# Constant products in TensorE's waits, and two preparations moved, in a four-block network kernel

**Profile.** The page is one execution under the profiler, slowest core; times in us unless marked ns, Lnnn a source line. Parts: engine busy times, 40 slices in busy tenths (PEclk is TensorE's granted clock), DMA queues, the critical chain, the costliest instruction groups (busy, mean ns, idle before and its releaser), DMA issues.

```text
span 716.7 us, 11369 instructions
## 1 busy us (share of the span) xinstructions
PE 600.3 (84%) x3322; PEld 386.1 (54%) x3322; DVE 450.4 (63%) x1323; ACT 366.1 (51%) x777; POOL 261.0 (36%) x349
## 2 busy tenths in 40 slices
PE   5778594658999999999978897898999999994384
PEld 3565233556555555555546676796455454463252
DVE  5543897877777787777775477475333333438566
ACT  3223495175534444444435454355667677535385
POOL 6400745160454443543453000170333333335153
PEclk9975896555999999999988899976999999995596
DMA  4800000111625252433401000020422322100001
GB/s 107 155 6 1 2 0 1 29 32 38 146 59 123 62 113 64 107 70 86 90 0 38 1 0 1 1 50 1 125 59 59 87 61 59 30 2 0 0 2 59
DMA packets 24529, 34.57 MB, mean 48 GB/s; under 512 B 10984, under 2 KB 20224, under 8 KB 22368
## 3 DMA queue, kind: packets, MB, share of 16 engines
q1 hardware_dynamic: 24480, 33.95, 20.5%
HBM read 32.50 MB, written 1.44 MB: 47 GB/s over the span
## 4 chain that ended last, share of the span: by engine, by line
PE 63%; DVE 22%; ACT 6%; issue 4%; POOL 3%; DVEq 1%; DMA 0%; ACTq 0%; POOLq 0%
PE ps L1779 14%; PE ps L2344 9%; PE ps L2360 8%; PE ps L1799 6%; DVE ST L484 3%; PE ps L2464 2%; PE ps L601 2%; PE ps L776 2%; PE ps L1375 1%; PE ps L1566 1%; PE ps L2737 1%; PE ps L2082 1%; PE ps L2060 1%; PE ps L2072 1%; DVE tk L1090 1%
## 5 line engine op out<-in xcount | busy, mean ns | idle before, releaser
L1477 POOL TENSOR_TENSOR out_acc<-out_acc,tok_tmp 128x512 f32<-128x512 f32 x80 | 103.7, 1297 | 215.3 <-DVE tok_tmp L1694 117.3
L1779 PE MATMUL ps<-tokT,w 128*128 128x512 f32 x512 | 136.9, 414 | 3.1 <-DVE hid_buf L1689 1.6
L1746 ACT ACTIVATE act_buf<-ps 128x512 f32<-128x512 f32 x128 | 75.9, 597 | 92.1 <-PE ps L1779 88.8
L1779 PEld LDWEIGHTS ps<-tokT,w 128*128 128x128 f32 x512 | 94.4, 193 | 52.7 <-issue 24.3
L2344 PE MATMUL ps<-tokT,w 128*128 128x512 f32 x256 | 70.7, 420 | 2.1 <-ACT hid_buf L2323 2.1
L2344 PEld LDWEIGHTS ps<-tokT,w 128*128 128x128 f32 x256 | 47.8, 197 | 29.5 <-ACT hid_buf L2323 14.2
L1689 DVE TENSOR_TENSOR hid_buf<-act_buf,ps 128x512 f32<-128x512 f32 x64 | 43.5, 686 | 20.3 <-ACT act_buf L1746 16.1
L1689 DVE TENSOR_TENSOR tok_split<-act_buf,ps 128x512 f32<-128x512 f32 x64 | 43.4, 686 | 16.0 <-ACT act_buf L1746 15.0
L529 ACT ACTIVATE U<-X,nmr,rstd 128x64 f32<-128x64 f32 x104 | 36.5, 429 | 22.9 <-POOL nmr L507 17.8
L2323 ACT ACTIVATE hid_buf<-ps,b 128x512 f32<-128x512 f32 x64 | 38.6, 683 | 17.1 <-PE ps L2344 17.1
L601 PE MATMUL ps<-ident,tok_split 128*128 128x128 f32 x128 | 27.2, 383 | 23.9 <-DVE tok_split L596 23.9
(11 more groups left out here) (471 smaller groups left out, 1133.9 us busy)
## 6 DMA issues: line engine op xcount, KB each, us to landing
disp_all<-disp_dram SPq DMA_DIRECT2D x32, 512.0 KB, 6.2
disp_all<-disp_dram SPq DMA_DIRECT2D x32, 256.0 KB, 3.9
w_raw<-in_L_ffn_w SPq DMA_DIRECT2D x4, 512.0 KB, 9.1
XIN<-in_x SPq DMA_DIRECT2D x4, 256.0 KB, 3.9
w_raw<-in_L_ffn_W SPq DMA_DIRECT2D x2, 512.0 KB, 6.1
out<-XIN SPq DMA_DIRECT2D x4, 256.0 KB, 2.2
fc_raw<-in_L_conv_upfc_w SPq DMA_DIRECT2D x1, 512.0 KB, 4.8
w<-in_L_ffn_w SPq DMA_DIRECT2D x1, 512.0 KB, 9.7
```

The lines of the kernel that those rows point to most:

```text
L1477: pool.tensor_tensor(out_acc[:, :], out_acc[:, :], weighed[p % 2], ALU.add).then_inc(mm["acc"].sem, 1)
L1746: act.activation(act_buf[e % 2][:, :], ps[:, e % 2, :], ACT.Silu).then_inc(mm["act"].sem, 1)
L1779: last = pe.matmul(ps[:, 2 * k + e % 2, :], w12[:, part, k, EXPERT1[e], :], tokT[:, bass.ts(i, CHUNK)], start=(part == 0), stop=(part == 1))
```

**Old kernel.**

| | before |
|---|---|
| median of 3 runs | 716.79 us (712.26 to 718.1) |
| profiled run: its time, its span | 718.42 us, 716.7 us |
| mean granted TensorE clock | 0.869 |
| TensorE busy | 600.3 us (84%), 3322 records |
| VectorE / ScalarE / GpSimd busy | 450.4 / 366.1 / 261.0 us |
| chain that ended last | TensorE 63%, VectorE 22%, ScalarE 6%, issue 4%, GpSimd 3% |

**Computes.**

```python
x = x + L0_conv(_ln_c(x))       # 3x3 conv to 32 clusters, softmax, pooled unit features, linear, two 1x1 convs
t = t + L0_ffn(_ln_t(t))        # 64 -> 256 -> 64 on the half of the tokens with the largest weight
x = x + L1_conv(_ln_c(x))       # Haar band means, argmax of four, squeeze and excite gate
t = t + L1_ffn(_ln_t(t))        # 16 experts, top 2, silu(h1) * h2
x = x + L2_conv(_ln_c(x))       # linear attention, k and v behind a depthwise 3x3 conv
t = t + L2_ffn(_ln_t(t))        # 8 experts, top 2, gelu
x = x + L3_conv(_ln_c(x))       # 3x3 conv with fake-quantized weights
t = t + L3_ffn(_ln_t(t))        # 8 experts, top 2 by image, gelu
```

**Modification.** A helper issues `count` products of a constant 128x128 float32 tile with itself into a bank of PSUM that holds nothing needed at that time. It is called from 24 lines of TensorE's program, 222 products in all, before a wait or between two. In `pairs` and `v_tensor` waits change their order. The preparation of the taps leaves the start of `v_vector`: four of the nine are made behind the first router's logits, the other five between the experts of the first chunk. The first eight of the sixteen bias products of block 2's experts are issued ahead of the last transposes of the queries. The places of the helper that the cut diff leaves out are of the same form: before the transposes of x (5), in `w0_tensor` (6), `logits_t` (2 in each of 4 groups), the end of the first block's loop (8 and 3), `u_tensor` (4, 3, 4), the attention (14, 3, 3) and the first experts of block 2 (10).

```diff
+        def keep_clock(pe, bank, count, tile=None):
+
+            tile = ones if tile is None else tile
+            for _ in range(count):
+                pe.matmul(ps[:, bank, 0:P], tile[:, :], tile[:, :], start=True, stop=True)
...
             def pairs(g):
 
-                pe.wait_ge(*m["f_xu"](g + 1))
-                pe.wait_ge(*m["f_xd"](g + 1))
                 if g >= 2:
                     pe.wait_ge(*m["f_ft"](g - 1))
                 elif g == 0:
+                    pe.wait_ge(*m["x1"](G - 1))
+                    keep_clock(pe, 0, 11)
                     pe.wait_ge(*m["x1"](G))
                     pe.wait_ge(*m["t_h"](G))
+                if g >= 1:
+                    keep_clock(pe, g % 2, 2)
+                pe.wait_ge(*m["f_xu"](g + 1))
+                pe.wait_ge(*m["f_xd"](g + 1))
...
         def v_vector(dve):
 
-            prep_taps(dve)
             dve.wait_ge(*m["v_w_ps"](1))
...
+                if b == 0:
+                    pe.wait_ge(*m["f_h"](2 * NCHUNK))
                 if b % BG == 0:
+                    keep_clock(pe, 3, 6)
                     if b // BG < G - 1:
                         pe.wait_ge(*m["v_u"](b // BG + 1))
                     else:
                         pe.wait_ge(*m["v_last"](1))
-                if b == 0:
-                    pe.wait_ge(*m["f_h"](2 * NCHUNK))
...
             last.then_inc(m["v_ori_ps"].sem, 1)
+            keep_clock(pe, 3, 6)
             pe.wait_ge(*m["v_ori"](1))
...
             prep_tensor(pe)
+            keep_clock(pe, 3, 4)
             pe.wait_ge(*m["v_w"](1))
...
-            for t in range(9):
+            place_taps(dve, range(4))
+
+        def place_taps(dve, taps):
+
+            for t in taps:
                 dve.tensor_scalar(wdw[:, t, 0, :], ident2[:, :], dw_hi[:, t:t + 1].bitcast(F32), None, ALU.mult)
                 dve.tensor_scalar(wdw[:, t, 1, :], ident2[:, :], dw_lo[:, t:t + 1], None, ALU.mult)
...
             router_logits(dve, mm, route1, 0, E1, b_gw[:, :], 6)
+            prep_taps(dve)
             for step in range(5):
                 router_top2(dve, mm, route1, 0, E1, step)
...
                         router_top2(dve, mm, route1, 1, E1, e)
+                        if e >= TOP2_STEPS:
+                            place_taps(dve, (e - TOP2_STEPS + 4,))
...
-            ln_tensor(pe, mm["fs"], mm["ft_ps"], mm["ft"], then=logits)
+
+            def fill(pe, g):
+
+                keep_clock(pe, 3, 8 if g == 0 else 3)
+            pe.wait_ge(*m["x3"](2))
+            keep_clock(pe, 3, 18)
+            ln_tensor(pe, mm["fs"], mm["ft_ps"], mm["ft"], then=logits, fill=fill)
...
                 ktr(j)
+                if j == NCHUNK - 1:
+                    bias_tensor(pe, 0)
                 if j % 2 == 1:
                     qtr(g)
...
-            ln_tensor(pe, mm["fs"], mm["ft_ps"], mm["ft"], then=lambda g: router_tensor(pe, g, gw2_6, E2, 7, mm["lg_ps"]), fill=bias_tensor)
+
+            def fill(pe, g):
+
+                if g == 1:
+                    bias_tensor(pe, g)
+                if g:
+                    keep_clock(pe, 2, 3)
+            ln_tensor(pe, mm["fs"], mm["ft_ps"], mm["ft"], then=lambda g: router_tensor(pe, g, gw2_6, E2, 7, mm["lg_ps"]), fill=fill)
...
+            keep_clock(pe, 4, 20)
             pe.wait_ge(*m["x7"](G))
-            ln_tensor(pe, m["i_fs"], m["i_ft_ps"], m["i_ft"])
+            ln_tensor(pe, m["i_fs"], m["i_ft_ps"], m["i_ft"], fill=lambda pe, g: keep_clock(pe, 4, 3))
...
+            keep_clock(pe, 4, 20)
             pe.wait_ge(*m["i_top"](1))
...
+            keep_clock(pe, 4, 4)
             pe.wait_ge(*m["i_ready"](1))
```

More of the change, by code:

```diff
@@ L420, in build @@
         s_cu, s_t, s_fc = [[sem(f"w_{part}_{step}") for step in ("ps", "copied")] for part in ("cu", "t", "fc")]
+        def keep_clock(pe, bank, count, tile=None):
+            tile = ones if tile is None else tile
+            for _ in range(count):
+                pe.matmul(ps[:, bank, 0:P], tile[:, :], tile[:, :], start=True, stop=True)
         def xt_tensor(pe):
             pe.wait_ge(s["ident"], 1)
+            keep_clock(pe, 2, 5, ident)
             for g in range(G):
@@ L449, in w0_tensor @@
             pe.transpose(ps[0:C, 1, 3 * C:3 * C + K0], cent_raw[:, :], ident[0:K0, 0:K0]).then_inc(s_t[0], 1)
+            keep_clock(pe, 2, 6, ident)
         def fc_tensor(pe):
@@ L785, in logits_t @@
                     pe.wait_ge(*m["c0_sub"](g))
+                keep_clock(pe, 6, 2, ident)
                 pe.wait_ge(*m["c0_cv"](g + 1))
@@ L818, in c0_tensor @@
                     logits_t(g)
+                if g == G:
+                    keep_clock(pe, 1, 8)
                 if g >= 1:
                     pool_up(g - 1)
+                    if g == G - 1:
+                        keep_clock(pe, 1, 3)
                     features(g - 1)
@@ L881, in u_tensor @@
             fc_tensor(pe)
+            keep_clock(pe, 1, 4)
             pe.wait_ge(*m["u_sq"](1))
@@ L2107, in qtr @@
             def qtr(g):
+                if g == G - 1:
+                    keep_clock(pe, 0, 3)
                 pe.wait_ge(*m["d_qn"](g + 1))
@@ L2113, in qtr @@
                         last.then_inc(m["d_qt_ps"].sem, 1)
+            keep_clock(pe, 0, 14)
             tr(0)
@@ L2164, in d_tensor @@
                     att(j + 1)
+                if j == 0:
+                    keep_clock(pe, 0, 3)
                 proj(j)
@@ L2365, in chunk @@
                 for p in range(PAIRS2):
+                    if p == 1 and prev is None:
+                        keep_clock(pe, 5, 10)
                     for u in range(4 * p, 4 * p + 4):
```

**Outcome.** The kernel now needs 1.0% less time.

| | before | with the change |
|---|---|---|
| median of 5 runs | 716.75 us (712.26 to 718.1) | 708.65 us (707.2 to 713.3) |
| ratio | | 0.9896, 95% interval 0.9856 to 0.9935 |
| profiled run: its time, its span | 718.42, 716.7 us | 713.3, 711.5 us |
| mean granted TensorE clock, profiled run | 0.869 | 0.926 |

The kernel is 8.1 us faster, 1.0%. The ratios weigh all runs and need not be those of the medians. The profiled run is the slowest of the five; the others have spans of 705.5 to 708.1 us and a mean clock of 0.930 to 0.950.

A forecast was written before the change was run, and what follows sets the result against it. The prediction saw TensorE carry 63% of the chain that ended last, about 188 us of the span at 1.2 GHz. Its terms, 20 + 4 + 1.75 - 3, about 23 us, gave 694 us, range 681 to 709.

The forecast's parts named there:

- Products raise the clock: In waits between small jobs, 222 constant products, 49 us at full clock, let TensorE enter the following work at 2.4 GHz.
- Halving 60 us would give 30, I count 20: Half of TensorE's 120 us at the lower level is on the path; halving gives 30, VectorE and ScalarE take part.
- Products that outlast their waits give back 3 us: Constant products on TensorE that run longer than the waits they fill cost an estimated 3 us.
- Moving the taps takes 4 us off the chain: The stretch from 125.89 to 129.87 us leaves the chain; at the new place VectorE waits for the router's exponentials.
- Half of the bias products leaves the chain, 1.75 us: Of the 3.50 us of bias products seen on the chain, half leaves it, 1.75 us.
- The way to a slower kernel: Bursts don't lift the clock, products cost 95 us, a quarter outlasts its waits: about 735 us; slower by over 1%, chance 0.06.

**Why the prediction had the direction right and the size wrong.**

The forecast was 694 us, 23 us faster; measured were 708.65, 8.1 us faster, just inside the range of 681 to 709. The main cause of the 8 us: the constant products in block 0 raise the clock where TensorE is itself what everything waits for. With the moves and only the first 58 of the 222 products the kernel took 710.36 us (ratio 0.986, 0.9798 to 0.9922); with the moves and no product 717.99 (1.0018, 0.998 to 1.0055). The 164 later products, together, bring nothing that can be measured: without 43 of them, those in block 1's gate and in block 2's router, and with the moved bias products back in their place, the kernel took 705.21 us, so these lose about what the other 121 win.

**Products raise the clock: right.** The mean granted clock went from 0.869 to 0.926 in the profiled run, and TensorE's own work from 600.3 to 564.1 us. In block 0's pooling products followed each other after 0.22 us instead of 0.43, and the stretch up to the transposes of block 1's squeeze weights took 113.35 us before and 114.10 with the moves alone, and 105.27 to 109.90 in the six profiles with these 58 products. The Trainium skill, "TensorE: Matmul & The Clock Gate", Part 1, says that the lower clock is the default and that activity lifts it; these runs agree.

**"Halving 60 us would give 30, I count 20": the step that failed most.** Half of TensorE's 120 us of busy time at the lower level was taken to be on the path, and its halving as gain. The share wasn't too high: by an estimate from ten-microsecond windows, each weighted by its granted clock, some 86 us of TensorE's rows in the chain before stood at the lower level. What failed is that a row made shorter was counted as time saved, and that the lower level was counted as gone, while 105 of 188 us of it were left in the profiled run. TensorE's own work did shrink by 36 us, but the clearest stretch outside block 0 shows it running ahead into a longer wait. Ahead of the first router's transposes of the dispatch weights, the waits of TensorE (waited for, us in total, times, longest) before were

```profile
PE ps L1384 <- ACT act_buf L1746: 3.4, 1, 3.4
```

and with the change

```profile
PE ps L1406 <- ACT act_buf L1775: 6.9, 1, 6.9
```

There the logits reach their first expert product 3.3 us sooner (160.30 - 153.54 = 6.76 us instead of 164.53 - 154.46 = 10.07), and the engine waits 3.5 us longer, for work that ScalarE and VectorE do in turn. Of that stretch, from the band logits to the first output product, 49.45 us with 58 products became 46.51 with all; the last router became 1.8 us shorter (29.23 to 27.45). Four other profiles with products there show 46.99 to 47.88 us for the one and 27.45 to 28.73 for the other. With block 0's 3.5 to 8.8 us these three places make an estimated 5 to 14 us; all that the products gain, in the kernel without those 43, measured 12.6 us in place of 20 (717.81 - 705.21, the medians on one chip). What the attention gives stays open: the kernels without any product there took 93.97, 97.07 and 91.07 us for it in their profiles, those with them 87.78, 91.24, 91.31, 91.41 and 96.22.

**"Products that outlast their waits give back 3 us": right in the whole time, but at a place and price that vary.** Between the medians of the whole change and of the kernel without the 43 products, 708.65 and 705.21 us, lie 3.4 us. The prediction priced a product at 0.22 or 0.43 us, from pooling products with 64 columns of result; the constant ones have 128 and cost 0.26 or 0.48 (six take 1.54 or 2.86 us). In the gate of block 1, six products stand ahead of each of four groups of band products. At the lower level six take 2.86 us, and ScalarE delivers a group every 3.3 us, of which TensorE needs 1.8: the wait holds 1.5 us. In the profiled run TensorE therefore set the pace, and the stage took 20.28 us instead of 14.58 with the moves alone, 5.7 us more; two other kernels with the same code in that stage took 16.27 and 15.49, the second with the clock up in it, so the price depends on the clock that the run happens to have there. In the second router the profiled run lost 4.2 us (33.51 against 29.26), of which 4.1 are nine products at the lower level (1.58 + 1.28 + 1.28 us in the chain); another kernel with the same code there took 29.24, and all profiles but that of the whole change lie between 29.17 and 29.73. Without these 43 products and with the bias half at its old place the kernel took 705.21 us (ratio 0.978, 0.9719 to 0.9841). Of the parts by themselves none can be told from the whole change: without 24 of the gate's products 708.77, with the bias half back 706.84, without the router's nine 707.94 us. Against the 710.36 us with the first 58 products alone, the 121 later ones left in that kernel bring some 5 us by the medians; the intervals overlap, but the four runs of each don't (702.89 to 706.25, and 708.53 to 711.22).

**"Moving the taps takes 4 us off the chain": zero net.** With both moves and no product the kernel took 717.99 us, ratio 1.0018, so this term and that of the bias products, 5.75 us together, measured nothing. The 4 us of the taps stood on the chain, but close behind the next bound: the last band products, which need ScalarE's last normalization, ended at 127.62 us, 2.3 us before the taps did (129.88), and with the moves alone the stage gained 2.3 us (16.92 to 14.58). Four of the nine taps went behind the first router's logits, where VectorE waited as forecast, and that stretch got no longer (48.94 us against 49.62). The new place of the other five is the first chunk of the experts, where VectorE gates one expert's hidden values after the other, and that stretch of experts got 2.7 us longer (195.50 to 198.24), all of it in that first chunk (24.06 to 26.81). VectorE's timeline with the change:

```profile
186.80 0.92 DVE L1657 TENSOR_SCALAR wdw<-ident,dw_hi 128x64 fp32r<-128x64 f32 x1
187.65 0.77 DVE L1658 TENSOR_SCALAR wdw<-ident,dw_lo 128x64 fp32r<-128x64 f32 x1
188.34 0.67 DVE L1716 TENSOR_TENSOR tok_split<-act_buf,ps 128x512 f32<-128x512 f32 x1
...
190.87 0.24 DVE L1657 TENSOR_SCALAR wdw<-ident,dw_hi 128x64 fp32r<-128x64 f32 x1
```

and TensorE's, which waits for those gates:

```profile
191.00 0.73 PE L1814 MATMUL ps<-tokT,w 128*128 128x512 f32 x2 [0.74 <-DVE tok_split L1716]
```

**"Half of the bias products leaves the chain, 1.75 us": wrong half.** The 3.50 us seen on the chain are the second half, which stayed. The first half filled the pause between the first two transposes of the second router. TensorE waited 0.71 us behind it before; with the half gone it waits 2.59 us, and the half stands on the chain ahead of that wait, with 1.87 us:

```profile
472.98 1.42 PE L601 MATMUL ps<-ident,tok_split 128*128 128x128 f32 x8 [0.71 <-DVE tok_split L596]
...
465.66 1.91 PE L609 MATMUL ps<-ident,tok_split 128*128 128x128 f32 x8 [2.59 <-DVE tok_split L604]
```

The first of these lines is of the kernel before, the second with the change. From there to the first output product it took 25.55 to 26.09 us in three profiles with the half in its old place, and 25.61 to 26.10 in four of the five with it moved (29.88 in that of the whole change), so nothing was won.

**The way to a slower kernel** (products at 0.43 us each, a quarter of them outlasting the wait, about 735 us) is what happened in the gate and the second router of the profiled run; block 0 outweighed it.

**What to carry to other kernels.**

Work put into waits to raise an engine's clock pays where that engine's own instructions stand one behind the other on the chain; elsewhere a higher clock mostly makes its waits longer. So go through the chain stage by stage, and take for each row no more than the time until the next engine's work, which ends just behind it, becomes the bound. Size such filling by its price at the lower clock against the wait that is left, since in some runs it will be paid at that price, and judge each site by taking out neighbouring sites together and by more than one profile. Before moving work off a chain, look at what ends just before it, and at how full the engine is at the new place.

**What the runs showed of the hardware that was not expected.**

The granted clock of a stretch isn't fixed by its code. In the gate of block 1, ten microseconds with TensorE almost without pause had 0.50 in the profiled run with the change, and the same code in another run (the kernel that lacks only the second router's nine products) 0.88 while less busy. The window of the first (length, busy by engine, PEclk):

```profile
110.00:120.00 10.00, 9.75 (x59) 9.02 (x59) 7.61 (x40) 8.12 (x24) 6.83 (x13) 0.50 0.01 2
```

and of the second:

```profile
107.00:117.00 10.00, 8.22 (x71) 7.42 (x70) 7.71 (x41) 8.01 (x24) 6.82 (x13) 0.88 0.01 2
```

The Trainium skill, in the same part of "TensorE: Matmul & The Clock Gate", calls the warm-up run-variable, which agrees; why the first stretch stayed low is open.

A tap's product on VectorE, 128x64 out of 128x64, takes 0.24 us when GpSimd is idle and 0.72 to 0.92 us while GpSimd works through 128x512 and 128x256 tensor operations (186.37 to 190.31 us in its timeline). Each slow one ends within 0.06 us after the GpSimd instruction beside it: the first two, of the lines shown above, end at 187.72 and 188.42 us, and these at 187.68 and 188.37:

```profile
186.37 1.31 POOL L1499 TENSOR_TENSOR out_acc<-out_acc,tok_tmp 128x512 f32<-128x512 f32 x1 [3.13 <-DVE tok_tmp L1721]
187.62 0.75 POOL L1576 TENSOR_TENSOR w<-w_whole,w 128x256 fp32r<-128x256 f32 x1
```

So a move of five taps, ten such instructions, costs VectorE 4.8 us at the new place, where they took an estimated 1.6 before (ten times the 0.16 us from one start to the next). The Trainium skill, "GPSIMD Engine Reference", 1. Specifications, says that GpSimd shares its SBUF interfaces with VectorE and that VectorE's instructions in a 2-port performance mode or with two SBUF inputs contend. The two durations agree with it; whether a tap's product is such an instruction no run here shows, and none took GpSimd's work away.
